# When ScalarE copies the finished rows of a graph-attention group out of PSUM, and which buffers the first-segment rows use

### Which function is being tuned?

```python
h = jnp.maximum(_layernorm(x, axis=-1), 0.0)
# second layer, 4 heads, sender = src, receiver = dst
Q = jnp.einsum('nf,hfo->hno', x, Wq)
K = jnp.einsum('nf,hfo->hno', x, Wk)
V = jnp.einsum('nf,hfo->hno', x, Wv)
s = jnp.einsum('hef,hef->eh', Q[:, receiver], K[:, sender]) * scale
m = jax.ops.segment_max(s, receiver, num_segments=n)
e = jnp.exp(s - m[receiver])
denom = jax.ops.segment_sum(e, receiver, num_segments=n)
num = jax.ops.segment_sum(e[..., None] * Vs, receiver, num_segments=n)
attn = num / denom_safe[..., None]        # 0 where a node has no edge
return x + attn.mean(axis=1) @ Wout
```

### Which lines change?

ScalarE's `take_out(g - 1)`, the last piece of its `group2(g)`, becomes `take_out(g - 2)` and stands between `first_segments(g - 1)` and `exponentials(g)`. `take_out(NG - 2)` follows the last `first_segments`. `head_rows` is now a pair of buffers used in turn, the second in an SBUF area (`src_everywhere`) that the search stage had used.

```diff
--- before.py
+++ after.py
@@ -209,7 +209,7 @@
         at += 2 * GA * FEAT
         rowsT = part(area_a, at, 2, 2, 2 * P)
         at += 8 * P
-        head_rows = part(area_a, at, GA + 1, HEADS * F1)
+        far_rows_at = at
         at += (GA + 1) * HEADS * F1
         assert at <= 16 * T
 
@@ -258,6 +258,7 @@
         late = sb("steps_and_stats", [P, CT * P // 2 + 4 * T])
         vb = sb("src_everywhere", [P, CT * P])
         steps = part(late, 0, CT * P // 2).bitcast(F16)
+        head_rows = [part(area_a, far_rows_at, GA + 1, HEADS * F1), part(vb[:, :], 0, GA + 1, HEADS * F1)]
         below = sb("below", [P, 4, T], BF16)
         dhi = sb("dst_steps_high", [P, T], F16)
         dlo = sb("dst_steps_low", [P, T], F16)
@@ -1003,7 +1004,7 @@
                 act.wait_ge(s_num, g + 1)
                 for t in range(GA):
                     last = nc.scalar.activation(
-                        head_rows[:, t, :], numer[:, b, :, 1 + t], ACT.Copy,
+                        head_rows[b][:, t, :], numer[:, b, :, 1 + t], ACT.Copy,
                         scale=last_of_first[:, g * GA + t:g * GA + t + 1])
                 last.then_inc(s_hb, 1)
 
@@ -1011,7 +1012,7 @@
                 act.wait_ge(s_osum, g + 1)
                 nc.scalar.copy(cols(aggr, g).rearrange("p t f -> p (t f)"), out_rows).then_inc(s_orow, 1)
                 if fits(g + 1):
-                    nc.scalar.copy(head_rows[:, GA, :], head_sum).then_inc(s_hkeep, 1)
+                    nc.scalar.copy(head_rows[(g + 1) % 2][:, GA, :], head_sum).then_inc(s_hkeep, 1)
 
             def group2(g, b):
 
@@ -1020,13 +1021,13 @@
                     segment_steps(g + 1, 1 - b)
                 if past(g, 0):
                     first_segments(g - 1, 1 - b)
+                if past(g, 1):
+                    take_out(g - 2)
                 exponentials(g, b)
                 if fits(g + 1):
                     src_deviation(g + 1)
                 if fits(g + 2):
                     src_square(g + 2, b)
-                if past(g, 0):
-                    take_out(g - 1)
 
             src_square(0, 0)
             src_square(1, 1)
@@ -1038,6 +1039,7 @@
                 group2(2 * k, 0)
                 group2(2 * k + 1, 1)
             first_segments(NG - 1, 1)
+            take_out(NG - 2)
             take_out(NG - 1)
             act.wait_ge(s_sm, NG + 1)
             nc.scalar.activation(end_w, end_diff, ACT.Exp).then_inc(s_e, 1)
@@ -1268,7 +1270,7 @@
                     pe.wait_ge(s_orow, g)
                     pe.wait_ge(s_hkeep, g)
                 for t in range(GA + 1):
-                    nc.tensor.matmul(head_sum, ident[:], head_rows[:, t, :], start=(t == 0), stop=(t == GA))
+                    nc.tensor.matmul(head_sum, ident[:], head_rows[g % 2][:, t, :], start=(t == 0), stop=(t == GA))
                 pe.wait_ge(s_val, g + 1)
                 for h in range(HEADS):
                     nc.tensor.matmul(out_rows, ident[:], heads_out[:, h].rearrange("p t f -> p (t f)"),
@@ -1898,7 +1900,7 @@
             for of in max_of:
                 v.memset(of, 0.0)
             v.memset(far_run, -FAR)
-            v.memset(head_rows[:, GA, :], 0.0)
+            v.memset(head_rows[0][:, GA, :], 0.0)
             v.drain().then_inc(s_yinit, 1)
             source_rows(0, 0)
             source_rows(1, 1)
```

### Where does the old version spend its time?

The page is one execution under the profiler, slowest core; times in us unless marked ns, Lnnn a source line. Parts: engine busy times, 40 slices in busy tenths (PEclk is TensorE's granted clock), DMA queues, the critical chain, the costliest instruction groups (busy, mean ns, idle before and its releaser), DMA issues.

```text
span 1174.9 us, 15843 instructions
## 1 busy us (share of the span) xinstructions
PE 789.8 (67%) x4531; PEld 605.5 (52%) x4531; DVE 926.6 (79%) x1666; ACT 863.9 (74%) x2448; POOL 809.0 (69%) x796
## 2 busy tenths in 40 slices
PE   1257877878878787878774342334588788888863
PEld 0145665756656575656653221222366666666652
DVE  6678787788788788787665877887798998989972
ACT  1458988888888889889874556777488888888860
POOL 6777777677677767777102777777777777767764
PEclk9857786877868777777976555555699999999996
DMA  5122312112212212122003434443000000000000
GB/s 120 40 47 57 91 28 60 44 32 55 82 43 53 67 47 75 41 58 60 4 32 109 136 95 121 110 130 83 15 13 13 11 11 11 12 10 11 11 10 6
DMA packets 41913, 60.36 MB, mean 51 GB/s; under 512 B 18705, under 2 KB 32325, under 8 KB 41572
## 3 DMA queue, kind: packets, MB, share of 16 engines
q1 hardware_dynamic: 13464, 46.79, 12.9%
q0 software_dynamic: 25184, 12.32, 6.7%
q10 hardware_dynamic: 3180, 0.26, 0.2%
HBM read 40.33 MB, written 19.37 MB: 51 GB/s over the span
## 4 chain that ended last, share of the span: by engine, by line
ACT 34%; DVE 22%; PE 19%; DVEq 10%; DMA 6%; issue 5%; POOL 4%; ACTq 0%; POOLq 0%
PE sums L1124 14%; ACT features_or_rows L1005 7%; ACT h1d_or_products L841 6%; DVEq L1873 5%; POOL x_rows L707 4%; ACT L993 3%; ACT L858 3%; DMA xin<-in_x 3%; DVE tens L1835 2%; DVE run L1862 2%; DVE dcen L1509 2%; DMA out_dram<-xin 2%; ACT run L996 2%; ACT L853 2%; ACT stack_turned L829 2%
## 5 line engine op out<-in xcount | busy, mean ns | idle before, releaser
L707 POOL DMA_INDIRECT x_rows<-in_x,src_index x196 | 203.3, 1037 | 94.0 <-PE tens L1119 48.6
L707 POOL DMA_INDIRECT x_rows<-in_x,dst_index x196 | 206.8, 1055 | 59.7 <-issue 53.6
L727 POOL DMA_INDIRECT agg_or_stacks<-run_sums,sum_row_index x196 | 202.0, 1030 | 60.9 <-issue 59.4
L734 POOL DMA_INDIRECT out_dram<-agg_or_stacks,scatter_index x196 | 192.9, 984 | 68.2 <-issue 61.6
L1124 PE MATMUL sums<-h1d_or_products,ident 128*128 128x192 f32 x848 | 192.3, 399 | 3.4 <-DVE h1d_or_products L1489 3.4
L1124 PEld LDWEIGHTS sums<-h1d_or_products,ident 128*128 128x128 f32 x848 | 184.1, 243 | 6.9 <-issue 3.9
L841 ACT ACTIVATE h1d_or_products<-tens,hid 128x48 f32<-128x48 f32 x896 | 175.4, 331 | 1.3 <-PE tens L1119 1.3
L1496 DVE TENSOR_TENSOR h1d_or_products<-tens,hid 128x768 f32<-128x768 f32 x140 | 130.5, 952 | 48.5 <-PE tens L1119 48.1
L1005 ACT ACTIVATE features_or_rows<-stack_turned,is_last 128x132 f32<-128x132 f32 x196 | 86.0, 520 | 43.3 <-DVE stack_turned L1844 43.3
L1204 PE MATMUL sums<-one_column,steps_and_stats 128*128 128x1 f16 x96 | 19.0, 198 | 111.5 <-DVE steps_and_stats L1598 81.3
L1204 PEld LDWEIGHTS sums<-one_column,steps_and_stats 128*128 128x128 f16 x96 | 12.2, 127 | 130.0 <-DVE steps_and_stats L1598 85.5
(11 more groups left out here) (349 smaller groups left out, 2318.7 us busy)
## 6 DMA issues: line engine op xcount, KB each, us to landing
src_everywhere<-src_by_columns SPq DMA_DIRECT2D x14, 896.0 KB, 6.9
xin<-in_x SPq DMA_DIRECT2D x27, 449.5 KB
out_dram<-xin SPq DMA_DIRECT2D x27, 449.5 KB
x_rows<-in_x,src_index POOLq DMA_INDIRECT x196, 3.4
x_rows<-in_x,dst_index POOLq DMA_INDIRECT x196, 3.4
run<-run_sums SPq DMA_DIRECT2D x1, 3136.0 KB, 10.4
agg_or_stacks<-run_sums,sum_row_index POOLq DMA_INDIRECT x196, 3.2
out_dram<-agg_or_stacks,scatter_index POOLq DMA_INDIRECT x196, 2.1
```

What stands on the lines that cost most here:

```text
L707: nc.gpsimd.indirect_dma_start(xs[:, t, side, :], None, x, bass.IndirectOffsetOnAxis(ap=idx[:, t:t + 1], axis=0)).then_inc(s_gath[g % LEAD ...
L727: nc.gpsimd.indirect_dma_start(aggr[:, t, :], None, rs, bass.IndirectOffsetOnAxis(ap=ridx[:, t:t + 1], axis=0)).then_inc(s_rsg[t // GA], 16)
L734: nc.gpsimd.indirect_dma_start(out, bass.IndirectOffsetOnAxis(ap=sidx[:, t:t + 1], axis=0), aggr[:, t, :], None, bounds_check=N - 1, oob_i ...
```

### How long did it take before?

| | before |
|---|---|
| time, median of 3 runs | 1175.18 us |
| the profiled execution's own time | 1176.94 us |
| its span | 1174.9 us |
| VectorE busy | 926.6 us (79%) |
| ScalarE busy | 863.9 us (74%) |
| GpSimd busy | 809.0 us (69%) |
| TensorE busy | 789.8 us (67%) |
| ScalarE's share of the chain of waits | 34% |
| L1005 (`first_segments`), x196 | 86.0 us busy, 43.3 us idle before them |

### What was predicted before the run?

The prediction took one loop per group between ScalarE and VectorE as the bound; 26 turns of 0.41 to 0.50 us, taken as 12, plus 0.5 us behind the last group, gave 1175.2 + 12.5 = 1187.7 us, range 1183.5 to 1191.0.

### Faster or slower?

The edit cost 0.85% of the run time.

The change makes the kernel slower: 1184.25 us (median of 9 runs, 1181.42 to 1188.17) against 1174.78 us (10 runs, 1170.35 to 1178.78) for the kernel before, a ratio of 1.0085 with a 95% interval of 1.0066 to 1.0103. The profiled execution took 1186.5 us, with a span of 1184.5 us against 1174.9 us.

What follows compares the result with a forecast made beforehand.

Steps and rivals of the forecast that it cites:

- The loop: Attention stage: one ScalarE and VectorE loop per group, 10.83 us a turn, was said to bound it, both engines' waits included.
- Nothing back from the old place: Where the copies ran before, ScalarE then idles 0.35 and 1.36 us; emptying that place was said only to lengthen idle time.
- The second buffer: The pair of head_rows buffers: said to remove a wait nowhere in the loop, as TensorE has read the old rows long before.
- TensorE's sums: In each group, TensorE's sums were said to start as much later as the exponentials end, with nothing won back.
- The size: Cost of the two copies per turn, 0.41 to 0.50 us; over 26 turns 10.7 to 13.0 us, taken as 12.
- Behind the last group: After the last group the copies stand ahead of TensorE's last sums, which was said to cost another 0.5 us.
- The rival that kept the time at 1175 us: Exponentials or scan released by something unchanged, so the copies vanish in an unseen wait; chance of within 0.2% 0.05.

### Why was the prediction right, and where its size was off?

What the time went to: the two copies of finished rows, moved from the end of a group's work to the place between the seven scaling instructions and the exponentials, delay the exponentials by 0.39 us in each of 26 groups, 10.1 us together, and the measured slowdown is 9.5 us. With nothing but these copies moved ahead of the scaling instructions, the lag and the second buffer kept, the kernel took 1174.45 us, against 1174.31 us for the kernel before in the same series of runs.

*The loop.* The forecast said that the attention stage is bound by one loop per group: scan, scaling of its results, table load and exponentials on ScalarE, VectorE's work up to the next scan. That held. The turn grew from 10.83 to 11.22 us, and the growth is the gap between the scaling's end and the table load, 0.02 us before and 0.41 us after. With two further copies in the same gap the turn took 11.70 us and the kernel 1195.77 us, so what is put there is paid again.

*Nothing back from the old place.* The forecast said that emptying it only lengthens idle time. ScalarE's wait for TensorE's transposes, right behind the old place, grew from 8.6 to 18.7 us over the stage, while VectorE's wait for the exponentials grew from 16.8 to 27.0 us.

*The second buffer.* The forecast said that it removes a wait that is nowhere in the loop. With the copies put back in their old place and only the second buffer kept, the kernel took 1174.26 us against 1174.31 us.

*TensorE's sums.* The forecast said that they start as much later as the exponentials end, and that nothing is won back by it. They start 0.49 us later (0.54 us behind the scaling instead of 0.05) and the exponentials 0.39 us, and nothing hangs on them. The run with two more ScalarE copies, behind the release of these sums and ahead of the exponentials, shows it: in 20 of 27 groups the sums still started 0.53 or 0.54 us behind the scaling, and the time rose by another 11.5 us.

*The size.* The forecast added 12.5 us, to 1187.7 us; measured are 9.5 us, to 1184.25 us, within the range of 1183.5 to 1191.0 us but under the sum. The term that was mis-sized is the cost per group: it was put at 0.46 us, the middle between two copies read alone (0.50 us) and the same less an overlap of 0.09 us. In the kernel after the change the two copies take 0.48 us from the first one's start to the second one's end (1019.40 to 1019.88), and the first starts 0.09 us before the scaling ends (1019.49). That makes 0.39 us, the overlap in full and below the low end of 0.41 us, and 26 groups of it are 10.1 us and not 12. The Trainium skill states on its page "ScalarE: Activation LUTs", section "What ACT_TABLE_LOAD costs", that back-to-back ACTIVATEs overlap by about 93 ns. The 0.09 us of this trace, between the last scaling ACTIVATE and the first copy, agree. The stage and what follows it grew by 10.5 us in the profiles (10.3 and 0.2); what is left between that and the measured 9.5 us lies within the interval of the ratio (7.8 to 12.1 us), and in the profiles as a stage that began 0.92 us earlier.

*Behind the last group.* The forecast put 0.5 us there, because the copies stand ahead of TensorE's last sums. This step did not hold. The sums did start 0.5 us later (0.54 us behind the last scaling instead of 0.04), but they then took 3.36 us instead of 3.89, at a mean granted clock of 0.58 instead of 0.50, and VectorE's last result came no later: it started 21.06 us behind the start of the last scaling, where it had started 21.16 us behind it. In the kernel after the change the end is set by GpSimd's scatters instead, as the rows of the last group but one are released later; GpSimd's last scatter no longer waits for VectorE (2.42 us before). Between the two profiles this last stretch grew by 0.2 us (31.6 to 31.8 us), which is not clear of chance: it took 30.9 us with only the second buffer and 31.3 us with the copies ahead of the scaling.

*The rival that kept the time at 1175 us.* It needed the exponentials or the scan to be released by something unchanged. The table load follows the last instruction ahead of it by 0.02 us in both kernels, and VectorE waits for the exponentials in both.

### What carries over to other kernels?

An engine that waits once per turn is not free at every point of the turn: ScalarE idled 1.4 us per group ahead of the scan's end, yet 0.4 us of copies per group cost 9.5 us in all behind the scan's end and nothing ahead of it. Before moving work on an engine, mark in the timeline which stretch lies between the event that ends its wait and the result that another engine waits for; work belongs on the other side of that wait. A lag of one group and a second buffer cost nothing here, but brought nothing either: no wait on that buffer was in the chain.

### What did the runs show that was not expected?

A VectorE copy of 4 elements per partition, in the loop of every version, takes 0.12 us in most groups and up to 0.36 us in others. Nearly all of the long ones end together with an indirect transfer of GpSimd. These are two successive groups of the kernel before, in the timeline:

```profile
1009.12 0.98 POOL L734 DMA_INDIRECT out_dram<-agg_or_stacks,scatter_index  x1 [0.31 <-issue]
...
1009.79 0.32 DVE L1867 COPY run<-run 128x4 f32<-128x4 f32 x1
...
1020.71 0.99 POOL L734 DMA_INDIRECT out_dram<-agg_or_stacks,scatter_index  x1 [0.30 <-issue]
...
1020.82 0.12 DVE L1867 COPY run<-run 128x4 f32<-128x4 f32 x1
```

The copy that starts at 1009.79 ends at 1010.11, 0.01 us from the end of the scatter that began at 1009.12 (1010.10). The one that starts at 1020.82, 0.11 us into a scatter, takes 0.12 us. In the kernel before, 9 of its 27 occurrences between 846 and 1131 us take 0.17 us or more; eight of these end within 0.01 us of the end of a scatter, the ninth within 0.01 us of the end of one of the gathers that come before the scatters. In the kernel after the change it is 9 of 26, and with two more ScalarE copies in the loop 2 of 26. What decides it in all five profiles is how far the transfer had come: the 40 copies that began 0.61 to 0.82 us into a scatter or gather all lasted to within 0.01 us of its end, and the 60 that began 0.09 to 0.57 us into one took 0.12 or 0.13 us. Three that began in its first 0.07 us took 0.14 to 0.17 us, which stays unexplained; three that began in the last 0.08 us of one took 0.12 us. While GpSimd has output rows to scatter, its scatters follow each other at 1.29 us whatever the loop does, so the length of a turn shifts where in a scatter the copy falls, and a longer turn can win a little back, here 1.3 us over the stage with two more copies (a mean of 0.133 us for this copy against 0.184). The Trainium skill, page "SBUF — State Buffer", section "SBUF: two separate sides", says that VectorE in a two-port mode and GpSimd share a port pair that is locked for a whole instruction, so that whoever comes second waits for the end of the other. The waits that end with the scatter agree with it; the 60 copies that ran through in 0.12 or 0.13 us do not, if the row of a scatter or gather is taken as one instruction that holds the pair. No row shows in which mode the copy ran, and whether it is this lock was not tried.

In the run with two more copies, ScalarE's copy of 224 columns out of PSUM into SBUF took 0.32 us, and that of 224 columns from SBUF to SBUF 0.38 us: the same width is 0.06 us shorter from PSUM.
